# A graph network on one core: node products of the convolution and the message products on both row halves of TensorE, with moved stores, gathers and a bias add

## The chip, the cores and the metric

The kernel runs on one core of a Trainium2 chip. A core has five engines with instruction streams of their own: TensorE (PE), VectorE (DVE), ScalarE (ACT), GpSimd (POOL) and SyncE (SP). They wait for each other by semaphores. The metric is the device time of one launch in microseconds, as the median of several runs; the differences that are spoken of here are some tens of microseconds out of 7,470.

## The reference, cut to what matters

N = 12,500 nodes with D = 64 values each and 212,500 edges, which are sorted by their destination. Four layers follow each other; each takes the normalised nodes and adds its result to x.

```python
h = maximum(layernorm(x), 0); x = x + edge_mlp(h, edge_attr_64)     # softplus, two hidden layers, summed by dst; adds h too
h = maximum(layernorm(x), 0); x = x + ggnn(h, edge_type)            # msg = A[type] @ h[src], summed by dst, then a GRU
h = maximum(layernorm(x), 0); x = x + interaction(h, edge_attr_8)   # 8 bases per edge
h = maximum(layernorm(x), 0)
def sage(x, W_l, b, W_r):
    mean = segment_sum(x[src], dst) / clip(count, 1)
    return mean @ W_l + b + x @ W_r
h = relu(sage(h, W1_l, b1, W1_r))                                   # 64 -> 128
x = x + sage(h, W2_l, b2, W2_r)                                     # 128 -> 64
```

The change touches two places: the message products of the second layer, for each node h @ A[type] for all 8 types (64 x 512 values), and the last layer with its two convolutions.

## The kernel before, in words

All five engines run one hand-written program; each engine's order is the order in which its block of the code issues, and semaphores alone tie the engines together. Its stages, with the times of the profile: the edge network of layer 1 (up to 1432 us), the message stage (1432 to 1597), the edges of layer 2 with the GRU (to 3700), the edges of layer 3 (to 5953), the first sweep of the convolution (to 6773) and the second (to the end).

**Message stage.** Nodes stand in blocks of 128. A step j covers four blocks (`GB`): `turn_sums` and the sums of layer 1 (`sums_step`, L2219 to L2234) bring a finished sum to VectorE, which adds it to x (L1411) and then normalises two steps at once (L1421 and what follows, `norm_pair`). `turn_rows` (L2238) transposes four normalised blocks into 64 rows of a PSUM bank, `lift_rows` (L1926, ScalarE) copies them to `hT`, and `messages` (L2247) multiplies each block, 64 rows deep, by `w_typ`, 512 columns wide. `hT` has 128 rows in this stage, of which the lower 64 are constants: a row of ones and zeros; the rows of `w_typ` that answer to them are cleared by GpSimd at the start. Each product has a bank of its own and a semaphore wait on the step before. VectorE and ScalarE empty the banks, and SyncE stores the rows to HBM as `tab_msg`, from which the edges of layer 2 gather.

**Convolution sweep.** Both convolutions run as a loop of turns (`each_turn`, JD = 17 dense turns, numbered from 0 on TensorE). In a turn `dense(s_, i)` multiplies 98 node blocks by a strip of the adjacency matrix (L2546 whole and L2551 two blocks in the two column halves, both fp8). Between the blocks stand, at numbers from the table `STEPS`, the steps for one node group of 256 nodes each: `turn_own` (L2428, transposes the group's own rows into bank 0), `conv1` (L2453 with the summed rows and `w_c1l`, 64 deep; L2454 with the own rows and `w_c1r`, 65 deep, the 65th being the bias), `turn_hid` (L2463) and `conv2` (L2471). There are two or three such groups in a turn (`slots_of`), 49 in all; some of the last stand behind turn 17, where no dense work is left. Chunks of far edges, those outside of the strips, enter by `sum_far` (L2494), eight in a turn, each from four gathers of GpSimd (`gather_far`, L1089) and a mask that VectorE makes. 131 chunks (`NGC`) make a sweep, and GpSimd runs at most eight (`GATS`) ahead of TensorE. The few edges that fit nowhere are the rest: `gather_rest` (L1077, four gathers) stands ahead of the far gathers in GpSimd's row, needs a list that VectorE and SyncE prepare, and is used by `sum_rest` (L2505) behind the first dense turn.

**One group through the engines.** ScalarE (`conv_chain`) lifts the own rows to `hT` (L2080), issues the load of the next group's own rows, lifts the W_r half of conv1 (bank 1, columns 256 on), applies relu in place to the hidden rows (L2087) that VectorE has made of sum, count and own part (`hidden`), lifts the transposed hidden rows (L2089) and issues two stores, `tab_q` (L2091) and `q_parts` (L2093). These wait for VectorE's `rows_q`. The next group's lift stands behind them in ScalarE's row. `tab_q` is what the second sweep gathers.

**Start of the first sweep.** VectorE adds the output bias to all node blocks (L1843, `x` += `b_out`, 128 x 6272 values), then makes the masks of the far chunks (`mask_far`, L1769 among it) and then enters the turns.

Of the kernel before, what the change touches and what calls it, by code (L numbers as in the profile page):

```python
# [13 lines left out]
P128 = 128  # L14
# [38 lines left out]
def build_gnn(nc, t, out, n_nodes, chunks, np_nodes):  # L53
# [32 lines left out]
    with ctx:  # L86
# [135 lines left out]
        w_c1l = sb("w_c1l", [D, H])  # L222
        w_c1r = sb("w_c1r", [D + 1, H])
# [16 lines left out]
        assert PW * ITERS * P128 == NBAS * CH * CE and 2 * PW <= CE  # L240
        squares_nb = scr[:, 0:NB * D].rearrange("p (b c) -> p b c", b=NB)
# [123 lines left out]
        conv_of = Flow("conv", turned=2, lifted=2, formed=2, shaped=2, mixed=1, ordered=4, settled=1, stored=32)  # L365
# [236 lines left out]
        def chunk_loop(eng, stages, kind=None, base_lag=0, per=1, nodes=None, side=()):  # L602
# [70 lines left out]
            (w_typ[0:D, :], t["A_T"]), *((tab[SG * SN:NP, :], t["x"][SG * SN:NP, :]) for tab in (tab_u, tab_v, tab_h, tab_q)),  # L673
# [5 lines left out]
            (w_c1r[D:D + 1, :], t["c1_b"]),  # L679
# [7 lines left out]
                        (conv_of, w_c1l[:, :], t["c1_Wl"]), (out_of, w_c2[:, D:2 * D], t["c2_Wr"])]  # L687
        FIRST_ADJ = [(w_pp1[0:D, :], t["pp_W1"]), (w_c1r[0:D, :], t["c1_Wr"]), (w_c2[:, 0:D], t["c2_Wl"])]
        ALL_LOADED = 16 * (len(LOADS) + 1)
        N_CONSTS = 26  # L690
# [229 lines left out]
        def _(pool):  # L920
# [28 lines left out]
            for tile_, value in ((ones[:, :], 1.0), (ones_b[:, :], 1.0), (eps_c[:, :], EPS),  # L949
                                 (hT[D:P128, :, :], 0.0), (w_typ[D:P128, :], 0.0), (w_l0n[D:P128, :], 0.0), (hT[D:D + 1, :, :], 1.0),  # L950
# [131 lines left out]
            def gather_far(s_, table):  # L1082

                for k in range(NGC):
# [11 lines left out]
            gather_far(0, tab_h)  # L1096
            pool.wait_ge(conv_of.sems["stored"], NSEQ * conv_of.adds["stored"] + 16)
            gather_rest(1, tab_q)
            gather_far(1, tab_q)


        @block.vector
        def _(dve):
# [719 lines left out]
            def conv_turn(s_):  # L1823

                def turn(i, even):
# [17 lines left out]
            order(nc.vector.tensor_tensor(x[:, 0:NBS, :], x[:, 0:NBS, :], b_out.unsqueeze(1).to_broadcast([P128, NBS, D]), ALU.add))  # L1843
# [9 lines left out]
        def _(act):  # L1853
# [219 lines left out]

            def conv_chain(i, even):
                for slot in slots_of(i) if isinstance(i, int) else range(SLOTS):
                    t_, g = turn_of(i, slot), group_of(i, slot)
# [13 lines left out]
                    taken(conv_of, "settled", 0, t_)  # L2090
                    act.dma_start(tab_q[bass.ds(g * SN, SN), :].rearrange("(k p) c -> p k c", p=P128), rows_o) \  # L2091
                       .then_inc(f.sems["stored"], 16)
                    act.dma_start(q_parts[:, bass.ds(g * SB, SB), :], q_three).then_inc(f.sems["stored"], 16)  # L2093
# [543 lines left out]
```

## Time and profile before

| | |
|---|---|
| time before, median of 3 runs | 7469.97 us (7462.54 to 7474.29) |
| the profiled execution | 7463.71 us |
| its span | 7462.2 us |
| mean granted clock of TensorE | 0.875 of full speed |
| busy share of the span: TensorE, VectorE, GpSimd, ScalarE | 88%, 67%, 67%, 42% |
| first sweep of the convolution | 5953 to 6773 us |
| second sweep | 6773 to 7462 us |

The busy shares are means over stages with different limits, so they don't tell what an edit in one stage is worth. The granted clock is given as a share of full speed, which is 2.4 GHz; 0.5 is 1.2 GHz. A row of a timeline gives start and length in microseconds, the engine, the line, the operation, what it writes and reads, and how many such instructions stand together; in brackets the idle time ahead of it and what ended it. An f32 product is two MATMUL records.

### The profile page before, as it was taken

The numbers are of one execution on the slowest core, as the hardware profiler recorded it, in microseconds if no ns is written. First come the engines' busy times: TensorE is split into PE (matmuls) and PEld (weight loads), VectorE is DVE, ScalarE is ACT, GpSimd is POOL, SyncE is SP. The second block draws the span as 40 slices with busy tenths as digits, with TensorE's granted clock in tenths as the row PEclk, the third lists the DMA queues.
The fourth block names the chain that finished last, engine by engine and source line by source line (L and its number), as shares of the span: only waits on it lengthen the run. The fifth ranks groups of instructions, "written<-read, shape, count | busy, mean of one in ns | idle before, by whom it ended". The sixth has DMA issues, their size and how long they took to land.

```text
span 7462.2 us, 163583 instructions
## 1 busy us (share of the span) xinstructions
PE 6579.3 (88%) x34776; PEld 3312.2 (44%) x34937; DVE 5031.1 (67%) x15475; ACT 3097.6 (42%) x5005; POOL 4977.7 (67%) x6108
## 2 busy tenths in 40 slices
PE   6999999966778787777769999999999899998998
PEld 4666666533333333333324444444444344443443
DVE  7777777647888888888846777777777743332222
ACT  4777777634555555555523333333333201110000
POOL 4545445337777777777757777777777577664776
PEclk9999999975665656666679999999999999998999
DMA  4333333332232323332322222222222266665765
GB/s 128 107 106 107 106 106 107 98 133 83 85 90 85 92 83 90 89 89 84 91 50 61 62 61 63 61 62 62 61 63 61 55 186 182 182 180 167 200 196 157
DMA packets 774173, 769.90 MB, mean 103 GB/s; under 512 B 242632, under 2 KB 585733, under 8 KB 773957
## 3 DMA queue, kind: packets, MB, share of 16 engines
q1 hardware_dynamic: 575701, 589.32, 25.5%
q0 software_dynamic: 147776, 160.99, 10.6%
q10 hardware_dynamic: 50544, 17.90, 1.0%
q8 instruction: 54, 0.88, 0.0%
q14 instruction: 98, 0.80, 0.0%
HBM read 581.18 MB, written 187.29 MB: 103 GB/s over the span
## 4 chain that ended last, share of the span: by engine, by line
PE 56%; POOL 20%; issue 10%; DVE 8%; SPq 3%; DMA 1%; ACT 1%; DVEq 1%; POOLq 0%; ACTq 0%; another core or an unknown queue 0%
POOL zone L1050 15%; PE ps L2386 8%; PE ps L2546 7%; PE ps L2194 6%; PE ps L2176 5%; PE ps L2201 5%; POOL zone L1089 4%; PE ps L2378 4%; PE ps L2551 4%; PE ps L2405 2%; DVE zone L1366 2%; PE ps L2192 2%; PE ps L2371 2%; PE ps L2367 2%; PE ps L2396 1%
## 5 line engine op out<-in xcount | busy, mean ns | idle before, releaser
L1050 POOL DMA_INDIRECT zone<-tab_msg,zone x1664 | 1637.9, 984 | 522.3 <-issue 514.1
L1050 POOL DMA_INDIRECT zone<-tab_u,src_i x1664 | 1601.9, 963 | 562.0 <-issue 548.6
L1366 DVE TENSOR_TENSOR zone<-ps,zone 128x512 f32<-128x512 f32 x1664 | 1067.9, 686 | 450.6 <-PE ps L2378 232.5
L2015 ACT ACTIVATE zone<-ps 128x792 fp8e4<-128x792 f32 x1200 | 967.1, 829 | 880.8 <-PE ps L2350 863.5
L2350 PE MATMUL ps<-zone 128*128 128x396 bf16 x2400 | 932.2, 478 | 284.1 <-DVE zone L1652 151.2
L2176 PE MATMUL ps<-zone 128*128 128x64 f32 (+1 forms) x6656 | 830.2, 282 | 183.2 <-DMA zone<-tab_msg,zone 163.5
L1652 DVE TENSOR_SCALAR zone<-tT,zone 128x392 bf16<-128x392 f16 x2400 | 969.6, 404 | 0.0
L2176 PEld LDWEIGHTS ps<-zone 128*128 128x128 f32 (+1 forms) x6656 | 753.0, 196 | 329.7 <-issue 284.5
L2386 PE MATMUL ps<-zone,w_bas 128*64 128x512 f32 x3328 | 897.7, 618 | 0.0
L2546 PE MATMUL ps<-zone 128*128 128x512 fp8e4 x3332 | 841.9, 382 | 26.4 <-DMA zone<-adj 16.1
L1331 DVE SCALAR_TENSOR_TENSOR zone<-zone,ps 128x512 f32<-128x512 f32 x832 | 566.9, 687 | 274.7 <-ACT zone L1916 174.4
L2041 ACT ACTIVATE zone<-ps 64x512 f32<-64x512 f32 x832 | 491.7, 591 | 493.2 <-PE ps L2371 483.8
L1650 DVE TENSOR_SCALAR zone<-tT,zone 128x128 bf16<-128x128 f16 x2400 | 658.1, 274 | 3.3
L1089 POOL DMA_INDIRECT zone<-tab_h,src_i x524 | 503.8, 961 | 202.6 <-issue 143.7
L1914 ACT ACTIVATE zone<-ps 128x512 f32<-128x512 f32 x832 | 496.8, 597 | 281.5 <-PE ps L2201 227.5
L1089 POOL DMA_INDIRECT zone<-tab_q,src_i x524 | 500.3, 955 | 159.7 <-issue 158.2
L2350 PEld LDWEIGHTS ps<-zone 128*128 128x128 bf16 x2400 | 237.3, 111 | 823.4 <-ACT zone L2015 329.0
L2378 PE MATMUL ps<-zone 128*128 128x512 bf16 x1503 | 492.8, 385 | 98.5 <-DVE zone L1366 91.7
L1916 ACT ACTIVATE zone<-zone 128x512 f32<-128x512 f32 x832 | 524.4, 630 | 26.4
L1783 DVE TENSOR_TENSOR acc<-acc,ps 64x64 f32 x524 | 114.6, 219 | 600.7 <-PE ps L2494 523.9
L2194 PE MATMUL ps<-w_l0m,zone 128*128 128x128 f32 x3328 | 481.9, 288 | 0.0
L1001 POOL TENSOR_TENSOR zone<-zone 128x128 f32<-128x128 f32 x416 | 190.0, 457 | 411.8 <-DVE zone L1309 410.3
(320 smaller groups left out, 8876.1 us busy)
## 6 DMA issues: line engine op xcount, KB each, us to landing
zone<-adj SPq DMA_DIRECT2D x238, 768.0 KB
adj<-zone SPq DMA_DIRECT2D x150, 784.0 KB, 3.4
zone<-in_dst_row SPq DMA_DIRECT2D x832, 128.0 KB, 2.7
zone<-in_ea_T SPq DMA_DIRECT2D x416, 128.0 KB, 2.6
zone<-src_lin SPq DMA_DIRECT2D x2448, 0.5 KB
zone<-adj SPq DMA_DIRECT2D x34, 896.0 KB
tab_msg<-zone SPq DMA_DIRECT2D x104, 256.0 KB, 2.1
zone<-tab_msg,zone POOLq DMA_INDIRECT x1664
```

Of the source, the lines that this page charges most:

```text
L1050: nc.gpsimd.indirect_dma_start(out=gat(e, u)[:, k, :], out_offset=None, in_=table, in_offset=bass.IndirectOffsetOnAxis(ap=numbers[:, c * T ...
L1089: nc.gpsimd.indirect_dma_start(out=gat_c[:, number % GATS, n, :], out_offset=None, in_=table, in_offset=bass.IndirectOffsetOnAxis(ap=src_i ...
L1366: nc.vector.tensor_tensor(zed[:, b % SL, :], bank(2 + b % 2), inter[:, u % 2, b % 2, :], ALU.mult) \
L1650: nc.vector.tensor_scalar(hot_lo[w % HOTS], iota_h[:, 0:P128], codes[:, w:w + 1], None, ALU.is_equal)
L1652: nc.vector.tensor_scalar(hot_hi[w % HOTS][:, 0:CW], iota_rows[:, :, 0:WIDE], codes[:, GW + w:GW + w + 1], None, ALU.is_equal) \
L2015: nc.scalar.activation(staging[m][:, :, at_ * 2 * WN:(at_ + 1) * 2 * WN].rearrange("p b (w d) -> p w b d", w=2), pair_[:, :, 0:CX].rearran ...
L2176: last = mm(bank(banks[u % len(banks)])[0:width, 0:W], values(u)[:, k, :], sel(e, u)[:, k, :], start=k == 0, stop=k == TL - 1)
L2194: last = mm(out_[:, k, :], hid1[:, u % 2, k * P128:(k + 1) * P128], w_l0m[:, :], start=False, stop=k == TL - 1)
L2350: mm(bank(4 + w % 4)[:, 0:CX], hot_lo[w % HOTS], hot_hi[w % HOTS], start=True, stop=True) \
L2378: mm(bank(2 + b % 2), pair[:, b, :], bas[:, u, :], start=True, stop=True).then_inc(bas_spread, 1)
L2386: mm(bank(4)[(b % 2) * D:(b % 2 + 1) * D, :], w_bas[:, b // 2, :], zed[:, b % SL, :], start=b < 2, stop=b >= NBAS - 2).then_inc(weighed, 1)
L2546: mm(bank(4 + even).rearrange("p (s d) -> p s d", d=SUB), xp(b, 0, 2 * D), a_buf(c)[:, :, b - CUTS[c], :], start=b == 0, stop=b == NBS - 1)
```

## The change

**Messages.** A second copy of A is loaded to rows 64 to 127 of `w_typ`. `turn_rows` sends even blocks by transpose to rows 0 to 63 of the bank and odd blocks by a product with the identity to rows 64 to 127 (a plain product, as the transposed rows end in the other half); `lift_rows` copies 128 x 256 instead of 64 x 512; `messages` multiplies from alternate halves and waits once for each pair of banks.

**Convolution products.** `w_c1l` and `w_c1r` become one tile `w_c1`, W_l in rows 0 to 63 and W_r in rows 64 to 127; the bias moves to `b_c1`. `turn_own` is a product with the identity into rows 64 to 127 of bank 0, `conv1` takes sums from the upper half into bank 1 and own rows from the lower half into bank 0. The relu goes into the lift of the transposed hidden rows, with the bias as that activation's own; `turn_hid` waits for VectorE directly.

**Stores, gathers, bias add.** Behind turn 17 the two stores of a group are issued after the next group's lift (`store_q`). The far gathers of the first eight chunks of sweep 2 are issued ahead of the rest gathers. The bias add goes in four pieces into VectorE's first turn.

```diff
-        w_c1l = sb("w_c1l", [D, H])
-        w_c1r = sb("w_c1r", [D + 1, H])
+        w_c1 = sb("w_c1", [P128, H])
+        b_c1 = sb("b_c1", [P128, 1])
...
+        rows_T = ring_mem[:, 11 * CE:12 * CE].rearrange("p (s c) -> p s c", s=2)
...
-            (w_typ[0:D, :], t["A_T"]), *(...)
+            (w_typ[0:D, :], t["A_T"]), (w_typ[D:P128, :], t["A_T"]), *(...)
...
+            gather_far(0, tab_h, 0, NGC)
             pool.wait_ge(conv_of.sems["stored"], NSEQ * conv_of.adds["stored"] + 16)
+            gather_far(1, tab_q, 0, GATS)
             gather_rest(1, tab_q)
-            gather_far(1, tab_q)
+            gather_far(1, tab_q, GATS, NGC)
...
+                        if s_ == 0 and isinstance(i, int) and i == 1 and u < 4:
+                            b0, b1 = u * NBS // 4, (u + 1) * NBS // 4
+                            order(nc.vector.tensor_tensor(x[:, b0:b1, :], x[:, b0:b1, :],
+                                                          b_out.unsqueeze(1).to_broadcast([P128, b1 - b0, D]), ALU.add))
...
             dve.wait_ge(x_ahead, 32)
-            order(nc.vector.tensor_tensor(x[:, 0:NBS, :], x[:, 0:NBS, :], b_out.unsqueeze(1).to_broadcast([P128, NBS, D]), ALU.add))
             mask_far()
...
-                nc.scalar.activation(hT[0:D, j % 2, :], bank(2 + j % 2)[0:D, :], ACT.Copy).then_inc(rows_lifted, 1)
+                nc.scalar.activation(rows_T[:, j % 2, :], bank(2 + j % 2)[:, 0:2 * P128], ACT.Copy).then_inc(rows_lifted, 1)
...
             def conv_chain(i, even):
...
-                    nc.scalar.activation(hT[0:D, 0, 0:SN], bank(0)[0:D, 0:SN], ACT.Copy).then_inc(f.sems["lifted"], 1)
+                    nc.scalar.activation(hT[D:P128, 0, 0:SN], bank(0)[D:P128, 0:SN], ACT.Copy).then_inc(f.sems["lifted"], 1)
+                    if before is not None:
+                        store_q(turn_of(i, before), group_of(i, before))
...
-                    nc.scalar.activation(self_part, by_block(bank(1)[:, SB * H:2 * SB * H]), ACT.Copy) \
+                    nc.scalar.activation(self_part, by_block(bank(0)[:, SB * H:2 * SB * H]), ACT.Copy) \
                         .then_inc(f.sems["shaped"], 1)
-                    wait_flow(act, f, "mixed", 0, t_)
-                    nc.scalar.activation(hidn, hidn, ACT.Relu).then_inc(f.sems["shaped"], 1)
                     wait_flow(act, f, "turned", 0, t_, 1)
-                    nc.scalar.activation(tT[:, 0, 0:SN], bank(0)[:, 0:SN], ACT.Copy).then_inc(f.sems["lifted"], 1)
...
+                    nc.scalar.activation(tT[:, 0, 0:SN], bank(0)[:, 0:SN], ACT.Relu, bias=b_c1[:, 0:1]) \
+                        .then_inc(f.sems["lifted"], 1)
+                    if at_end:
+                        before = slot
+                    else:
+                        store_q(t_, group_of(i, slot))
...
+                    to = bank(2 + j % 2)[half(k), k // 2 * P128:(k // 2 + 1) * P128]
+                    if k % 2 == 0:
+                        last = nc.tensor.transpose(to, h[:, j * GB + k, :], ident[:, :])
+                    else:
+                        last = mm(to, h[:, j * GB + k, :], ident[:, :], start=True, stop=True)
...
+                    if j >= 1 and k % 2 == 0:
+                        pe.wait_ge(msg_settled, (j - 1) * GB + k + 2)
+                    mm(bank(4 + k), rows_T[half(k), j % 2, k // 2 * P128:(k // 2 + 1) * P128], w_typ[half(k), :],
+                       start=True, stop=True).then_inc(msg_formed, 1)
...
-                    last = nc.tensor.transpose(bank(0)[0:D, k * P128:(k + 1) * P128], own_rows[slot][:, k, :], ident[:, :])
+                    last = mm(bank(0)[D:P128, k * P128:(k + 1) * P128], own_rows[slot][:, k, :], ident[:, :], start=True, stop=True)
...
-                    mm(bank(1)[:, cols], sums_at(i, slot, k), w_c1l[:, :], start=True, stop=True)
-                    last = mm(bank(1)[:, SN + k * P128:SN + (k + 1) * P128], hT[0:D + 1, 0, cols], w_c1r[:, :],
+                    mm(bank(1)[:, cols], sums_at(i, slot, k), w_c1[0:D, :], start=True, stop=True)
+                    last = mm(bank(0)[:, SN + k * P128:SN + (k + 1) * P128], hT[D:P128, 0, cols], w_c1[D:P128, :],
                               start=True, stop=True)
```

What TensorE's row holds of one message step, before (sums and their transposes, the transposes of the rows, the products):

```order
L2219 MATMUL ps<-acc,w_l0o 65x512
L2221 MATMUL ps<-zone 65x512 x3
L2234 MATMUL ps<-ident,acc 128x65 x4
L2243 MATMUL ps<-ident,zone 64x128 x4
L2252 MATMUL ps<-zone,hT 128x512 x4
```

And the same step of TensorE with the change:

```order
L2236 MATMUL ps<-acc,w_l0o 65x512
L2238 MATMUL ps<-zone 65x512 x3
L2251 MATMUL ps<-ident,acc 128x65 x4
L2262 MATMUL ps<-ident,zone 64x128
L2264 MATMUL ps<-ident,zone 64x128
L2262 MATMUL ps<-ident,zone 64x128
L2264 MATMUL ps<-ident,zone 64x128
L2272 MATMUL ps<-zone 128x512 x4
```

The order of the step stays; two of the four transposes are now plain products (L2264), and the four products read `rows_T` instead of `hT`.

TensorE's row in a dense turn of the first sweep, from `turn_own` to `conv1` of one group, before:

```order
L2428 MATMUL ps<-ident,zone 64x128 x2
L2546 MATMUL ps<-zone 128x512 x6
L2551 MATMUL ps<-zone 64x512 x12
L2546 MATMUL ps<-zone 128x512 x2
L2453 MATMUL ps<-w_c1l,zone 128x128
L2454 MATMUL ps<-w_c1r,hT 128x128
L2453 MATMUL ps<-w_c1l,zone 128x128
L2454 MATMUL ps<-w_c1r,hT 128x128
L2546 MATMUL ps<-zone 128x512 x3
```

And with the change (`w_c` stands for `w_c1`):

```order
L2448 MATMUL ps<-ident,zone 64x128 x2
L2566 MATMUL ps<-zone 128x512 x6
L2571 MATMUL ps<-zone 64x512 x12
L2566 MATMUL ps<-zone 128x512 x2
L2473 MATMUL ps<-w_c,zone 128x128
L2474 MATMUL ps<-w_c,hT 128x128
L2473 MATMUL ps<-w_c,zone 128x128
L2474 MATMUL ps<-w_c,hT 128x128
L2566 MATMUL ps<-zone 128x512 x3
```

Nothing moves here: the products keep their places, and only the rows that they read and the banks that they write are others.

GpSimd's row between the sweeps, before (L1089 far gathers, L1077 rest gathers):

```order
L1089 DMA zone<-tab_h,src_i 128x64 x524
L1071 UNCONDITIONAL_BRANCH
L1073 UNCONDITIONAL_BRANCH
L1073 ISA
L1077 DMA zone<-tab_q,idx 128x64 x4
L1073 REGISTER_ALU
L1073 COMPARE_AND_BRANCH
L1071 REGISTER_ALU
L1071 COMPARE_AND_BRANCH
L1089 DMA zone<-tab_q,src_i 128x64 x524
```

And with the change:

```order
L1090 DMA zone<-tab_h,src_i 128x64 x524
L1090 DMA zone<-tab_q,src_i 128x64 x32
L1072 UNCONDITIONAL_BRANCH
L1074 UNCONDITIONAL_BRANCH
L1074 ISA
L1078 DMA zone<-tab_q,idx 128x64 x4
L1074 REGISTER_ALU
L1074 COMPARE_AND_BRANCH
L1072 REGISTER_ALU
L1072 COMPARE_AND_BRANCH
L1090 DMA zone<-tab_q,src_i 128x64 x492
```

Thirty-two far gathers, the first eight chunks of the second sweep, have moved ahead of the loop with the four rest gathers; the other 492 stay behind it.

## Rows read from the trace of the kernel before

**Rows 1.** Timeline, TensorE, one message step; start us, length us, engine, line, operation
```profile
1508.42 1.02 PE L2219 MATMUL ps<-acc,w_l0o 128*65 128x512 f32 x2
...
1510.61 3.60 PE L2252 MATMUL ps<-zone,hT 128*128 128x512 f32 x8
1514.05 1.02 PE L2219 MATMUL ps<-acc,w_l0o 128*65 128x512 f32 x2
```

**Rows 2.** Timeline, VectorE, the first operation of three normalisations
```profile
1462.33 0.69 DVE L1421 TENSOR_REDUCE mean<-x_nodes 128x8 f32<-128x512 f32 x1
...
1471.65 0.69 DVE L1421 TENSOR_REDUCE mean<-x_nodes 128x8 f32<-128x512 f32 x1
...
1571.43 0.69 DVE L1421 TENSOR_REDUCE mean<-x_nodes 128x8 f32<-128x512 f32 x1
```

**Rows 3.** Windows: stretch, length, busy PE PEld DVE ACT POOL, clock, DMA, GB/s
```profile
6006.50:6013.00 6.50, 6.41 (x30) 2.68 (x31) 4.96 (x9) 0.38 (x1) 4.98 (x6) 0.57 0.18 35
6678.33:6723.40 45.07, 45.07 (x310) 22.09 (x310) 16.53 (x54) 4.98 (x13) 12.62 (x13) 1.00 0.64 169
6723.00:6773.00 50.00, 22.85 (x94) 14.99 (x90) 15.76 (x48) 6.86 (x18) 0.00 (x0) 0.56 0.12 34
```

**Rows 4.** Page, costliest groups, far gathers: busy, mean ns | idle before, releaser
```profile
L1089 POOL DMA_INDIRECT zone<-tab_q,src_i x524 | 500.3, 955 | 159.7 <-issue 158.2
```

**Rows 5.** Timeline, end of the second sweep, GpSimd and TensorE
```profile
7446.46 0.94 POOL L1089 DMA_INDIRECT zone<-tab_q,src_i  x1 [0.30 <-issue]
...
7436.71 1.70 PE L2551 MATMUL ps<-zone 128*64 128x512 fp8e4 x14
...
7451.42 0.70 PE L2494 MATMUL ps<-zone 128*64 128x64 f32 x8 [6.46 <-DMA zone<-tab_q,src_i]
```

**Rows 6.** Timeline, behind the last dense turn, TensorE and ScalarE, one group
```profile
6737.70 0.63 PE L2428 MATMUL ps<-ident,zone 128*64 128x128 f32 x2
6741.21 0.76 PE L2453 MATMUL ps<-w_c1l,zone 64*128 64x128 f32 x2 [2.88 <-ACT hT L2080]
...
6747.94 0.63 PE L2428 MATMUL ps<-ident,zone 128*64 128x128 f32 x2
...
6745.24 0.42 ACT L2087 ACTIVATE zone<-zone 128x256 f32<-128x256 f32 x1 [0.68 <-DVE zone L1728]
```

**Rows 7.** Timeline, TensorE, third layer: two products in column halves
```profile
4504.91 1.08 PE L2386 MATMUL ps<-zone,w_bas 128*64 128x512 f32 x4
```

**Rows 8.** Timeline, start of the first sweep: VectorE, GpSimd, TensorE
```profile
5997.29 6.69 DVE L1843 TENSOR_TENSOR x_nodes<-x_nodes,zone 128x6272 f32<-128x6272 f32 x1
...
5998.13 6.67 POOL L1089 DMA_INDIRECT zone<-tab_h,src_i  x1 [0.30 <-issue]
...
6006.59 0.69 PE L2494 MATMUL ps<-zone 128*64 128x64 f32 x8 [7.40 <-DVE zone L1769]
```

**Rows 9.** Timeline, TensorE, one group's steps within a dense turn
```profile
6663.12 0.38 PE L2428 MATMUL ps<-ident,zone 128*64 128x128 f32 x2
...
6664.73 1.49 PE L2551 MATMUL ps<-zone 128*64 128x512 fp8e4 x12
...
6666.68 0.49 PE L2453 MATMUL ps<-w_c1l,hT 64*128 64x128 f32 x2
6667.10 0.49 PE L2454 MATMUL ps<-w_c1r,hT 65*128 65x128 f32 x2
...
6668.26 0.81 PE L2546 MATMUL ps<-zone 128*128 128x512 fp8e4 x3
...
6674.43 0.61 PE L2471 MATMUL ps<-w_c,tT 128*128 128x128 f32 x4
```

**Rows 10.** Timeline, start of the second sweep: SyncE, GpSimd, TensorE
```profile
6773.02 1.30 SPq L910 DMA_DIRECT2D zone<-q_parts  x3
...
6782.74 0.94 POOL L1077 DMA_INDIRECT zone<-tab_q,idx  x1 [85.95 <-DVE zone L1692]
...
6811.97 0.63 PE L2505 MATMUL ps<-zone 128*64 128x64 f32 x8
```

More of the change, by code:

```diff
@@ L364, in build_gnn @@
         sum_of = Flow("sum", staged=1, formed=1, ordered=17, settled=1, stored=16)
-        conv_of = Flow("conv", turned=2, lifted=2, formed=2, shaped=2, mixed=1, ordered=4, settled=1, stored=32)
+        conv_of = Flow("conv", turned=2, lifted=2, formed=2, shaped=1, mixed=1, ordered=4, settled=1, stored=32)
         out_of = Flow("out", turned=1, settled=1, stored=16)
@@ L672, in build_gnn @@
             (w_l0o[:, 0:D], t["L0_W3"]), (b_l0o[:, 0:D], t["L0_b3"].to_broadcast([P128, D])),
-            (w_typ[0:D, :], t["A_T"]), *((tab[SG * SN:NP, :], t["x"][SG * SN:NP, :]) for tab in (tab_u, tab_v, tab_h, tab_q)),
+            (w_typ[0:D, :], t["A_T"]), (w_typ[D:P128, :], t["A_T"]), *((tab[SG * SN:NP, :], t["x"][SG * SN:NP, :]) for tab in (tab_u, tab_v, tab_h, tab_q)),
             (w_hh[0:D, 0:2 * D], t["w_hh_T"][:, 0:2 * D]), (w_hh[0:D, 3 * D:4 * D], t["w_hh_T"][:, 2 * D:3 * D]),
@@ L949, in _ @@
             for tile_, value in ((ones[:, :], 1.0), (ones_b[:, :], 1.0), (eps_c[:, :], EPS),
[L950 removed]
+                                 (hT[D:P128, :, :], 0.0), (w_l0n[D:P128, :], 0.0), (hT[D:D + 1, :, :], 1.0),
                                  (tT[D:D + 1, :, :], 1.0), (w_l0o[:, D:D + 1], 0.0), (b_l0o[:, D:D + 1], 1.0),
@@ L1080, in gather_rest, with gather_far @@
                             ).then_inc(rest_in[s_], 16)
-            def gather_far(s_, table):
-                for k in range(NGC):
+            def gather_far(s_, table, first, last):
+                for k in range(first, last):
                     number = s_ * NGC + k
@@ L2072, in take_far, with store_q @@
                 return nc.scalar.activation(far_sum, acc[0:D, bass.ds(group_of(i, slot) * SN, SN)], ACT.Copy)
-            def conv_chain(i, even):
-                for slot in slots_of(i) if isinstance(i, int) else range(SLOTS):
-                    t_, g = turn_of(i, slot), group_of(i, slot)
+            def store_q(t_, g):
+                taken(conv_of, "settled", 0, t_)
+                act.dma_start(tab_q[bass.ds(g * SN, SN), :].rearrange("(k p) c -> p k c", p=P128), rows_o) \
+                   .then_inc(f.sems["stored"], 16)
+                act.dma_start(q_parts[:, bass.ds(g * SB, SB), :], q_three).then_inc(f.sems["stored"], 16)
+            def conv_chain(i, even):
+                at_end = isinstance(i, int) and i >= JD
+                slots = slots_of(i) if isinstance(i, int) else range(SLOTS)
+                before = None
+                for slot in slots:
+                    t_ = turn_of(i, slot)
                     if slot == 2:
@@ L2083, in conv_chain @@
                     wait_flow(act, f, "formed", 0, t_)
-                    nc.scalar.activation(self_part, by_block(bank(1)[:, SB * H:2 * SB * H]), ACT.Copy) \
+                    nc.scalar.activation(self_part, by_block(bank(0)[:, SB * H:2 * SB * H]), ACT.Copy) \
                         .then_inc(f.sems["shaped"], 1)
-                    wait_flow(act, f, "mixed", 0, t_)
-                    nc.scalar.activation(hidn, hidn, ACT.Relu).then_inc(f.sems["shaped"], 1)
                     wait_flow(act, f, "turned", 0, t_, 1)
-                    nc.scalar.activation(tT[:, 0, 0:SN], bank(0)[:, 0:SN], ACT.Copy).then_inc(f.sems["lifted"], 1)
[L2090 to L2093, printed above, removed]
+                    nc.scalar.activation(tT[:, 0, 0:SN], bank(0)[:, 0:SN], ACT.Relu, bias=b_c1[:, 0:1]) \
[4 more added lines that the diff above has]
+                        store_q(t_, group_of(i, slot))
+                if before is not None:
+                    store_q(turn_of(i, before), group_of(i, before))
             def out_chain(i, even):
@@ L2249, in messages @@
                 for k in range(GB):
-                    if j >= 1:
-                        pe.wait_ge(msg_settled, (j - 1) * GB + k + 1)
-                    mm(bank(4 + k), hT[:, j % 2, k * P128:(k + 1) * P128], w_typ[:, :], start=True, stop=True) \
-                        .then_inc(msg_formed, 1)
+                    if j >= 1 and k % 2 == 0:
+                        pe.wait_ge(msg_settled, (j - 1) * GB + k + 2)
+                    mm(bank(4 + k), rows_T[half(k), j % 2, k // 2 * P128:(k // 2 + 1) * P128], w_typ[half(k), :],
+                       start=True, stop=True).then_inc(msg_formed, 1)
             pe.wait_ge(agg_added, P * CH + RING)
```

13 lines of the change are left out of this document (5 added, 8 removed).

## Prediction

> **What bounds the kernel now.** I read the busy shares by stretch first, then the timeline of each stretch that the diff touches. Four places matter. The edge stages between them are not changed, so they move as a block.
>
> In the message stage one step takes 5.63 us on TensorE without a gap: 2.19 us for sums and transposes, 3.44 for the eight passes of four message products [rows 1]. VectorE is close behind: before the messages fill the pipe, its normalisations, each of two steps, follow each other after 9.32 us [rows 2], because the next sums wait for its add. That is a second limit of 4.66 us a step.
>
> The first sweep of the convolution is TensorE's: a full turn keeps it busy for all of its 45.07 us [rows 3]. In the second, GpSimd is nearly even with it: 524 far gathers of (500.3 + 159.7) / 524 = 1.26 us each are 660 us [rows 4], and TensorE ends waiting for the last of them [rows 5].
>
> Between the sweeps stands a serial tail, in which TensorE, ScalarE and VectorE take turns and the granted clock is 0.56 [rows 3, 6].
>
> **Message products in halves.** Four products with 64 live rows become two pairs, one of each pair on rows 0 to 63, the other on rows 64 to 127. No row shows two row halves at once. The nearest shows column halves: two f32 products of 512 columns in 1.08 us [rows 7] where one takes 1.02 [rows 1]. The bounds for four products are 3.44 us (no overlap) and half of it, 1.72; I take 1.9, near the column case, which has the same type and width. Two identity products take the place of two transposes, a few tenths at most. TensorE's step would be 1.9 + 2.2 + 0.2 = 4.3 us, below VectorE's 4.66, so VectorE is late next, and this term hardly depends on how good the overlap is. From the fourth to the thirteenth normalisation there are nine intervals, 1571.43 - 1471.65 = 99.8 us now [rows 2]; 9 x 9.32 is 83.9, so 15.9 us less. Six steps follow that have messages but no sums. I give them 2 us in all: TensorE alone could give back six times 1.5, but the message stores, 1 MB a step, then come closer together. **Minus 18 us**, bounds -14 and -22. All edge work behind it hangs on the last of these stores and shifts with it. The second copy of w_typ costs one more SyncE issue at the start, while TensorE still waits for VectorE; one GpSimd memset less is worth half a microsecond: **-0.5**.
>
> **Bias add in pieces.** At the start of the first sweep the 6.69 us add L1843 stands ahead of the masks, and TensorE waits 7.40 us for these [rows 8]. Cut in four and put into the first turn, it leaves this path: 6.6 us, and 1.9 us of the 6.5 in which the granted clock is 0.57 after the wait [rows 3]. The price: a gather of GpSimd that fell into L1843 took 6.67 us [rows 8], where the mean is 0.955 [rows 4], and now four adds of about 1.7 us fall among the gathers of the first turn, when chunks arrive just as TensorE wants them (four gathers, a chunk, are 5.03 us; a turn of three groups has 45.07 / 8 = 5.6 for a chunk, the first turn less). I charge 4 of 6.7 us, with 0 and 6.7 as bounds. **Minus 4.5 us.** The Trainium skill (SBUF — State Buffer, section "SBUF: two separate sides") states an exclusive lock on the port pair that VectorE and GpSimd share; the one long gather agrees; by that rule all 6.7 would be charged and 1.8 us stay as the gain.
>
> **Node products.** The four conv1 products of a group take 6666.68 to 6668.26, 1.58 us for eight passes, 0.2 us each, while two more passes of the plain form cost (0.61 - 0.38) / 2 = 0.115 us each [rows 9]. Conv1 alternates a form of 64 rows with one of 65, so the array changes its form at each product. After, all four have 64 rows, in alternating halves: ideal 0.43 us plus 0.1 to 0.2 for coming and going, worst eight plain passes, 0.9, plus the same, 1.05. I take 0.8, between the two. Turning a group's own rows needs four passes for two, +0.23. So -0.78 + 0.23 = -0.55 a group, bounds -0.7 and -0.3. Of the 49 groups 45 lie in dense turns, on TensorE's path: a turn of three groups, 45.07 us [rows 3], would fall by 1.7 and still be longer than the 8 x 5.03 = 40.2 us that GpSimd needs for its chunks. **Minus 24 us** (-13 to -32). The relu that leaves ScalarE is hidden in the turns and counts in the tail alone.
>
> **Tail.** A group takes 6737.70 to 6747.94 = 10.24 us [rows 6]. With late stores the lift no longer waits for the rows and the two issues of the group before: of 2.88 us of TensorE idle some 0.6 stay, -2.3. The four products at half clock go from 2.9 to some 1.5 us, -1.4. The relu of 0.42 us goes, -0.45 with its hand-over; two more identity passes, +0.3. That is -3.9 a group. The first group has no store ahead of it (-1.6), the next two give 3.9 each, the last 1.9 only, because the stores at the end of turn 17 still stand ahead of it in ScalarE's row. **Minus 11 us** (-8 to -14).
>
> **Early far gathers.** When q is stored, SyncE issues its loads at 6773.02, but GpSimd starts at 6782.74, since its four rest gathers need VectorE's list [rows 10]. After, 32 far gathers come first, so GpSimd gains 9.5 us. But then the rest gathers stand behind them in its row: all 36 are issued by 6773 + 36 x 1.26 = 6818, and land some 4 us later (the one issued at 7446.46 is used at 7451.42 [rows 5]), at 6822. TensorE ends its first dense turn and asks for the rest sum at 6811.97 [rows 10]. It idles some 10 us, warms up again (2 us), and GpSimd, with eight chunks out, stands still too until TensorE takes the first. From there TensorE is the bound: the end of its dense work, 7436.71 + 1.70 = 7438.4 less 3 us of waits in the turns, moves to 7447.5, and from there 16 us follow: 4.8 of VectorE's block ahead of the last far sum, whose start in [rows 5] is 10.8 us from the end, and the hand-overs. That is 7463.5 to 7465.5 against 7462.2. **Plus 2.5 us**, bounds -4 (a stall of 4 us) and +7.
>
> **Sum.** -18 - 0.5 - 4.5 - 24 - 11 + 2.5 = -55.5. The profiled execution took 7463.71 us, so 7408; the median of the three runs, 7469.97, is 6.3 us above it, and I forecast the median: 7414.
>
> **Rivals.** (1) *Row halves of f32 don't run at once.* For it: no row shows them. Against it: column halves do. Then messages are a little slower (+3), conv1 takes 1.05 us (-13), the tail gives 9: 7470 + 3 - 0.5 - 4.5 - 13 - 9 + 2.5 = 7448. (2) *Each change of the half costs what the change from 64 to 65 rows costs now*, (1.58 - 8 x 0.115) / 4 = 0.17 us a product. Place: the message step, which turns from 3.44 to 4.1 us with no overlap, +17 over 26 steps; conv1 keeps its 1.58 and the turns add 0.23 x 45 = +10; the tail gives 8: 7470 + 17 - 0.5 - 4.5 + 10 - 8 + 2.5 = 7486, slower. It decides where the change of half eats the overlap, from about 0.1 us a product on. Against it: twelve half products of L2551, in alternating column halves, show 1.49 us [rows 9], 0.12 each. The Trainium skill (TensorEngine Tiling (Array Packing), "Key Properties") says that changing the tiling mode drains the array, not changing the tile alone; by that this rival falls, and the dear passes of conv1 today agree with the first half of the sentence. (3) *The early gathers do what they say*: the rest sum is there in time, sweep 2 stays GpSimd's and ends 9 us earlier, and conv1 reaches 0.65 (-31): 7395.
>
> **Chances.** Forecast 0.66, (1) 0.13, (2) 0.05, (3) 0.16. Range 7388 to 7446: it leaves out (2), half of (1) and the far end of (3). 0.2% is 15 us, about what a measurement can tell from no change. Faster by more: the forecast, (3) and over half of (1), 0.91; same 0.05; slower 0.04.
>
> **What would show it.** A message step near 4.7 us with TensorE waiting for VectorE's add; conv1 below 0.9 us; dense turns of 43.4; tail groups of some 6.3; TensorE idle for some 10 us behind the first dense turn of sweep 2, ended by a gather of tab_q, and no wait for the last far gather. I am wrong if conv1 stays above 1.2 us, if the message step stays above 5, or if that stall is missing.

## The result and the profile after

The changed kernel takes 7405.59 us (median of four runs, 7402.64 to 7414.55) beside 7470.68 us: a ratio of 0.9916, 95% interval 0.9899 to 0.9934. It is faster by 65 us, and by 55.5 us from one profiled span to the other. The forecast was a median of 7414 us, and 55.5 us less than the profiled execution of before.

The page of the changed kernel, its head and its busy shares:

```profile
span 7406.7 us, 164037 instructions
PE 6552.2 (88%) x35087; PEld 3274.1 (44%) x35087; DVE 5031.9 (68%) x15478; ACT 3071.1 (41%) x4956; POOL 4983.3 (67%) x6107
```

The shares hardly move, and they could not tell where the time went. Four marks in TensorE's timeline can: its first sum product of the message stage, the first product of gathered messages, the first dense product of each sweep. The stretches between them:

| stretch | before | after | difference |
|---|---|---|---|
| start to the first sum product | 1432.7 | 1431.4 | -1.3 |
| message stage, to the first gathered messages | 172.8 | 157.7 | -15.1 |
| edges of layers 2 and 3 | 4355.7 | 4357.3 | +1.6 |
| first sweep, with its tail | 815.8 | 777.4 | -38.5 |
| second sweep, to the end | 685.1 | 683.0 | -2.2 |

**The message stage.** TensorE's timeline after, one step, which answers to [rows 1] (start, length, engine, line, operation, operands, records):

```profile
1507.76 1.07 PE L2236 MATMUL ps<-acc,w_l0o 128*65 128x512 f32 x2
...
1509.57 0.27 PE L2262 MATMUL ps<-ident,zone 128*64 128x128 f32 x1
1509.77 0.43 PE L2264 MATMUL ps<-ident,zone 128*64 128x128 f32 x2
1510.13 0.30 PE L2262 MATMUL ps<-ident,zone 128*64 128x128 f32 x1
1510.36 0.43 PE L2264 MATMUL ps<-ident,zone 128*64 128x128 f32 x2
1510.72 1.99 PE L2272 MATMUL ps<-zone 64*128 64x512 f32 x8
1512.64 1.07 PE L2236 MATMUL ps<-acc,w_l0o 128*65 128x512 f32 x2
```

A step is 1512.64 - 1507.76 = 4.88 us, where it was 5.63. The eight passes of the products take 1.92 where they took 3.44. But the four turns of the rows take 1509.57 to 1510.72, 1.15 us, where four transposes took 0.43, and no bracket stands behind any row: no idle time of TensorE shows in the step.

**conv1 in a dense turn**, TensorE's timeline after, which answers to [rows 9]:

```profile
6643.31 0.37 PE L2473 MATMUL ps<-w_c,zone 64*128 64x128 f32 x1
6643.32 0.37 PE L2474 MATMUL ps<-w_c,hT 64*128 64x128 f32 x1
6643.53 0.27 PE L2473 MATMUL ps<-w_c,zone 64*128 64x128 f32 x1
6643.53 0.27 PE L2474 MATMUL ps<-w_c,hT 64*128 64x128 f32 x1
...
6643.96 0.82 PE L2566 MATMUL ps<-zone 128*128 128x512 fp8e4 x3
```

A pass of the sums (rows 0 to 63) and one of the own rows (64 to 127) start within 0.01 us of each other. That is what no row of before showed: two row halves at work at once. The four products take 0.65 us for 1.58.

**The tail**, TensorE's timeline after, which answers to [rows 6]:

```profile
6687.06 1.06 PE L2448 MATMUL ps<-ident,zone 128*64 128x128 f32 x4
...
6693.64 1.12 PE L2448 MATMUL ps<-ident,zone 128*64 128x128 f32 x4
6695.47 0.55 PE L2473 MATMUL ps<-w_c,zone 64*128 64x128 f32 x1 [0.71 <-ACT hT L2094]
...
6700.28 1.12 PE L2448 MATMUL ps<-ident,zone 128*64 128x128 f32 x4
...
6707.02 1.12 PE L2448 MATMUL ps<-ident,zone 128*64 128x128 f32 x4
6710.75 0.55 PE L2473 MATMUL ps<-w_c,hT 64*128 64x128 f32 x1 [2.62 <-ACT hT L2094]
...
6723.72 5.30 PE L2566 MATMUL ps<-zone 128*128 128x512 fp8e4 x12 [8.09 <-DMA zone<-q_parts]
```

A group takes 6.64 us for 10.24, and the wait for the lift is 0.71 for 2.88; the last group still waits 2.62.

**The second sweep**, GpSimd and TensorE, which answers to [rows 5] and [rows 10]:

```profile
6767.68 1.11 PE L2525 MATMUL ps<-zone 128*64 128x64 f32 x8 [7.65 <-DMA zone<-tab_q,idx]
...
6773.16 1.19 POOL L1090 DMA_INDIRECT zone<-tab_q,src_i  x1 [7.07 <-PE ps L2514]
...
7383.71 1.70 PE L2571 MATMUL ps<-zone 128*64 128x512 fp8e4 x14
...
7391.20 0.94 POOL L1090 DMA_INDIRECT zone<-tab_q,src_i  x1 [0.30 <-issue]
...
7395.92 0.69 PE L2514 MATMUL ps<-zone 128*64 128x64 f32 x8 [6.44 <-DMA zone<-tab_q,src_i]
```

The stall behind the first dense turn is there, and GpSimd stands still through it for 7.07 us. But TensorE still ends in a wait for the last far gather, as before.

### The profile page after: what moved, and what is told of

Same layout as the page of the kernel before. It is cut to its first block, busy times and chain, and to the rows that moved or that the text cites. A ratio compares the mean times of both kernels' runs of the same rounds, so it can differ in the third digit from the quotient of the medians.

```text
span 7406.7 us, 164037 instructions
## 1 busy us (share of the span) xinstructions
PE 6552.2 (88%) x35087; PEld 3274.1 (44%) x35087; DVE 5031.9 (68%) x15478; ACT 3071.1 (41%) x4956; POOL 4983.3 (67%) x6107
## 4 chain that ended last, share of the span: by engine, by line
PE 59%; POOL 18%; issue 9%; DVE 8%; SPq 3%; DMA 1%; ACT 1%; DVEq 1%; POOLq 0%; ACTq 0%
POOL zone L1051 15%; PE ps L2566 9%; PE ps L2406 9%; PE ps L2211 6%; PE ps L2193 5%; PE ps L2218 5%; PE ps L2571 4%; PE ps L2398 4%; POOL zone L1090 2%; PE ps L2425 2%; PE ps L2209 2%; PE ps L2391 2%; PE ps L2387 2%; PE ps L2416 1%; DVE zone L1368 1%
## 5 line engine op out<-in xcount | busy, mean ns | idle before, releaser
L2398 PE MATMUL ps<-zone 128*128 128x512 bf16 x1664 | 529.9, 386 | 83.7 <-DVE zone L1368 82.1
```

What stands on the lines that cost most here:

```text
L2398: mm(bank(2 + b % 2), pair[:, b, :], bas[:, u, :], start=True, stop=True).then_inc(bas_spread, 1)
```

## The experiments

Each kernel is the changed one with one edit, but for e12, the kernel before, and e10, which has four. Stretches are those of the table, read from each run's own trace.

**One kernel against itself.** First, how far a stretch can be trusted.

> The changed kernel itself once more on the same chip, as the other side of the comparison: 7406 us as before, and the stretches 157.7, 777.4 and 683.0 again within 2 us. If the stretches of single runs scatter more than that, the differences of 2 to 6 us between single runs would show nothing.

Measured: 7404.61 us (7402.89 to 7407.52); stretches 158.5, 776.1 and 683.3, within 1.3 us of the first trace. The edge stretch, which no edit touches, goes from 4349.5 to 4361.7 us over the traces. But this pair is closer than the other traces are. Where no edit touches it, the message stage lies between 155.8 and 158.5 us in eight traces, the first sweep between 776.1 and 777.4 in six, and the second sweep with eight early chunks between 682.9 and 685.4 in seven, with 689.4 in an eighth (e5). A difference in one trace counts below only as far as it leaves these ranges; the whole time, which goes from 7402.6 to 7414.6 us in the changed kernel alone, can't tell 5 us.

> The kernel before once more, for a second trace of it: its profiled execution took 7463.71 us, 7 us under the median of its runs, so the difference of the two profiled executions, 55.5 us, is smaller than that of the medians, 65.1. If the edge stages scatter (from the first product of gathered messages to the first dense product of sweep 1: 4355.7 us before, 4349.5 to 4361.7 in ten runs of the changed kernel and its variants), the message stage, 172.8, and the two sweeps, 815.8 and 685.1, come out the same within 2 us, and what the time is above 7463 stands in the edge stages. If instead a sweep or the message stage is longer here, the change gave more there than the first pair of traces shows.

Measured: the profiled execution took 7463.70 us again (stretches 172.4, 815.7, 686.4, edges 4354.4), and the seven timed ones 7470.45 to 7478.20. So the stretches hold, as the first part of the expectation has it, but there was nothing over 7464 us to find in this trace: what the timed executions of the kernel before take beyond that is in no trace.

**Are the halves at work at once, or was only the 65th row dear?**

> The changed kernel with both conv1 products on rows 0 to 63 of the array: still 64 rows deep each, still without the bias row, into the same banks, but no alternation of halves. If the two halves run at once, conv1 now takes eight plain passes of 0.115 us and the change of form on either side, about 1.0 us where the changed kernel shows 0.65, and the stretch from the first dense product of sweep 1 to that of sweep 2 grows from 777.4 by 45 x 0.35 and four times some 0.7 in the tail, to 796. If only the change from 64 to 65 rows was dear and the halves give nothing, conv1 stays at 0.65 and the stretch at 777.

```diff
-nc.scalar.activation(hT[D:P128, 0, 0:SN], bank(0)[D:P128, 0:SN], ACT.Copy)
+nc.scalar.activation(hT[0:D, 0, 0:SN], bank(0)[0:D, 0:SN], ACT.Copy)
...
-last = mm(bank(0)[D:P128, k * P128:(k + 1) * P128], own_rows[slot][:, k, :], ident[:, :], start=True, stop=True)
+last = mm(bank(0)[0:D, k * P128:(k + 1) * P128], own_rows[slot][:, k, :], ident[:, :], start=True, stop=True)
...
-last = mm(bank(0)[:, SN + k * P128:SN + (k + 1) * P128], hT[D:P128, 0, cols], w_c1[D:P128, :],
+last = mm(bank(0)[:, SN + k * P128:SN + (k + 1) * P128], hT[0:D, 0, cols], w_c1r[:, :],
```

`w_c1r` is a tile of its own on rows 0 to 63. TensorE's timeline of this kernel, conv1:

```profile
6651.49 0.49 PE L2474 MATMUL ps<-w_c,hT 64*128 64x128 f32 x2
6651.81 0.38 PE L2475 MATMUL ps<-w_c1r,hT 64*128 64x128 f32 x2
6652.04 0.38 PE L2474 MATMUL ps<-w_c,hT 64*128 64x128 f32 x2
6652.26 0.38 PE L2475 MATMUL ps<-w_c1r,hT 64*128 64x128 f32 x2
6652.58 0.82 PE L2567 MATMUL ps<-zone 128*128 128x512 fp8e4 x3
```

1.09 us, and the sweep grows to 798.1: the overlap is worth 20.7 us of the sweep, 3.0 of them in the tail (39.6 us for 36.7). From 1.58 to 1.09 is what alternating 64 and 65 rows cost, from 1.09 to 0.65 what the halves give. The time, 7427.9 us, says the same. Both kernels write the sums' and the own rows' products to two banks, so what one bank would do is not shown.

**The bias add.**

> The changed kernel with the bias add whole again, ahead of the masks. Looked at: from the first dense product of sweep 1 to the first turned rows of turn 2, 91.2 us before and 86.9 with the change, of which some 1.2 us are the cheaper conv1 of two groups. The prediction: the pieces give 4.5 us, so the stretch grows by 4.5, to 91.4. What the trace of the changed kernel shows (TensorE waits 2.16 us for a group's hidden rows and 1.29 us for a gather in turn 1): the pieces give 3, so 90.0. In both cases TensorE waits some 7.4 us for the masks.

The edit puts the whole add ahead of `mask_far()` again. The stretch to turn 2 came out at 90.56 for 86.93, and the sweep at 781.0 for 777.4, 3.6 us by this pair. But with the pieces in turn 1 the stretch to turn 2 goes from 85.5 to 87.0 over seven traces, so the pieces are worth 3.5 to 5.1 us, and the 4.5 of the forecast lies within. The whole time, 7409.7 us, can't tell.

> The changed kernel with the four pieces of the bias add in VectorE's third turn instead of its first, each behind the group steps of its place. The theory: the pieces cost 2.16 us of wait for hidden rows, some 0.9 of half clock behind it and 1.29 us of wait for a gather in turn 1, all because VectorE and GpSimd are just in time there; in turn 3 GpSimd is eight chunks ahead and nothing waits. From the first dense product of sweep 1 to the first turned rows of turn 2, 86.9 us with the change and 90.6 with the add whole, should come out at 82.7, and the stretch of sweep 1, 777.4, at 773. The rival (the pieces were free, and those waits have other causes): 86.9 and 777 stay.

```diff
-                        if s_ == 0 and isinstance(i, int) and i == 1 and u < 4:
...
                                 piece(i)
+                        if s_ == 0 and isinstance(i, int) and i == 3 and u < 4:
...
```

Measured: 81.6 to turn 2, and 773.6 for the first sweep, 2.5 to 3.8 less than with the pieces in turn 1. What the pieces cost there stands in the trace of the changed kernel (VectorE's piece, the gather beside it, TensorE's two waits):

```profile
5993.12 1.75 DVE L1840 TENSOR_TENSOR x_nodes<-x_nodes,zone 128x1536 f32<-128x1536 f32 x1
...
5993.37 2.32 POOL L1090 DMA_INDIRECT zone<-tab_h,src_i  x1 [0.30 <-issue]
...
5995.66 0.66 PE L2483 MATMUL ps<-ident,zone 128*128 128x128 f32 x2 [2.16 <-DVE zone L1730]
...
6027.33 0.45 PE L2514 MATMUL ps<-zone 128*64 128x64 f32 x8 [1.29 <-DMA zone<-tab_h,src_i]
```

The first piece makes the group's hidden rows late, and TensorE waits 2.16 us for them; with the pieces in turn 3 the wait is 0.47. To turn 2 that is 3.8 to 5.4 us less, around the 4.2 that were expected. But the gather's 1.3 us did not go: TensorE waits 1.26 us for a gather in the turn to which the pieces moved. So GpSimd is not far enough ahead there to take the stretched gathers, and that half of the expectation's reason falls.

Nor did the whole time get shorter: 7408.2 us. The second sweep, which the edit does not touch, took 689.4 us in this trace. Its far gathers were slower, here in the changed kernel, in this one, in e2 and in e10 (two early chunks; e10 has the pieces in turn 3 too; busy us, mean ns, idle time before):

```profile
L1090 POOL DMA_INDIRECT zone<-tab_q,src_i x524 | 501.2, 956 | 230.5 <-issue 155.2
L1090 POOL DMA_INDIRECT zone<-tab_q,src_i x524 | 506.0, 966 | 231.7 <-issue 155.5
L1090 POOL DMA_INDIRECT zone<-tab_q,src_i x524 | 501.7, 957 | 223.7 <-issue 156.7
L1090 POOL DMA_INDIRECT zone<-tab_q,src_i x524 | 504.4, 963 | 221.6 <-issue 157.0
```

In the eleven traces without the pieces in turn 3 they take 500.1 to 502.2 us. So the later place gains in the first sweep and, in both traces that have it, comes with slower gathers in the second. Why is not shown.

**Messages.**

> The changed kernel with the message stage of before: four transposes, products on full 128 rows. Looked at: from the first to the last message product's neighbours, that is from TensorE's first sum product (1432.7 before, 1431.4 with the change) to the first product of gathered messages (1605.5 before, 1589.1 with the change): 172.8 and 157.7. The theory: halves in the message stage are worth the whole difference of 15.1 us, and the stretch comes back to 172.8; the steps take 5.63 again. A rival (the start-up, an earlier first sum by 1.3 us and nothing else outside of the steps) would leave part of it.

The edit is the message part of the diff, undone. Measured: 170.5 us, so 12.9 of the 15.1 come back, 12.0 to 14.7 by all traces of the stage. The steps take 5.63 us again. In this run the stage began at full clock: its first sum product took 1.04 us, where before it took 1.94, and its first step 1.53 us for 3.01. That is where most of the other 2 us are likeliest. The time is 7426.0 us, 20 more than the changed kernel's. In this trace 12.9 of them lie in the stage, 4.4 in the edges and 2.8 ahead of the stage, where traces of unchanged code differ as much; whether the edit has a part in these is not shown.

> The changed kernel with the four turns of a message step in another order: the two transposes, then the two plain products, instead of in alternation. In the changed kernel these take 1.16 us a step, 0.205 from a transpose to the product behind it and 0.36 from a product to the next, where two passes of one kind take 0.115 each. The theory, that each change between transposing and plain products costs some 0.1 to 0.14 us: 1.16 falls to 0.9, the step from 4.88 to 4.64, just below VectorE's 4.66, and the stretch from the first sum product to the first gathered messages from 157.7 to 154. The rival (the change of half costs it, or the product with the identity itself): 1.16 and 157.7 stay.

```diff
-                for k in range(GB):
+                for k in (0, 2, 1, 3):
```

TensorE's timeline of this kernel, one step's turns and products:

```profile
1476.79 0.38 PE L2262 MATMUL ps<-ident,zone 128*64 128x128 f32 x2
1477.11 0.65 PE L2264 MATMUL ps<-ident,zone 128*64 128x128 f32 x4
1477.69 1.99 PE L2272 MATMUL ps<-zone 64*128 64x512 f32 x8
1479.69 1.07 PE L2236 MATMUL ps<-acc,w_l0o 128*65 128x512 f32 x2
```

The turns take 0.90 us for 1.15, and the stage 152.7 for 157.7. The same six records in another order cost 0.25 us less. The order has two changes fewer between transposing and plain products, but also two changes fewer of the half that they write, since transposes write rows 0 to 63 and products rows 64 to 127. So this run does not tell the kind from the half, though the expectation names the half as the rival that it rules out. Only products of another type speak against the half: twelve fp8 products in alternating column halves take 1.49 us [rows 9]. The steps now go 4.62 and 4.70 in turn, 9.32 a pair, which is the pair of VectorE's normalisations in [rows 2], and VectorE waits 2.13 us a pair for the sums, as it does in the trace of before while the pipe fills. So the loop of VectorE's add and the next sums is reached here. The whole time, 7409.7 us, does not show the 5 us.

**The tail's stores.**

> The changed kernel with the two stores of a group issued at once also behind turn 17, as before the change. A group takes 10.24 us there before and 6.64 with the change. The theory: the late stores give 2.3 of it, the products and the relu the rest, so a group takes 8.9 here, and the stretch of sweep 1 grows by 1.6 + 2 x 2.3 = 6, from 777.4 to 783. The rival (the stores' wait is covered by VectorE's rows anyway): 6.64 and 777 stay.

Edit: `at_end = False`. TensorE's timeline of this kernel, two groups:

```profile
6688.54 1.12 PE L2448 MATMUL ps<-ident,zone 128*64 128x128 f32 x4
6691.92 0.55 PE L2473 MATMUL ps<-w_c,zone 64*128 64x128 f32 x1 [2.26 <-ACT hT L2094]
...
6696.73 1.12 PE L2448 MATMUL ps<-ident,zone 128*64 128x128 f32 x4
6700.47 0.55 PE L2473 MATMUL ps<-w_c,hT 64*128 64x128 f32 x1 [2.62 <-ACT hT L2094]
```

A group takes 8.19 and 8.55, and the tail from its first turned rows to the second sweep 39.8 us, beside 36.7 with late stores and 47.4 before. So late stores give 3.2 us of the tail, not 6: the wait for the lift is 2.26 and 2.62 us here, 0.71 and 0.56 with late stores, and 2.88 and 3.11 before. The rest of the change, the cheaper products and the relu, gives the other 7.6; 3.0 of them are the overlap by e3's tail, what the relu alone gives is not shown. The sweep was 779.7, the whole time 7406.2 us.

**The early gathers.**

> The changed kernel with one part undone: the four rest gathers of the second sweep stand ahead of all 524 far gathers again. Looked at: the stretch from TensorE's first dense product of the second sweep to the end, 685.1 us before and 683.0 us with the change. The prediction's theory (the early gathers make TensorE the bound and cost 2.5 us): the stretch gets shorter, to 680.5, and the time falls by 2.5. The rival, from the trace of the changed kernel, where GpSimd issues its last gather at 7391.20 and TensorE waits 6.44 us for it: GpSimd is the bound either way, it loses 9.5 us at the start and no longer stands still for 7.07 us, so the stretch grows back to about 685 and the time by 2. Both expect that TensorE's wait of 7.65 us behind the first dense turn is gone.

Edit: `gather_rest(1, tab_q)` ahead of `gather_far(1, tab_q, 0, NGC)`. Measured: 684.8 us, which is the rival's 685 and not the 680.5 of the theory. TensorE's wait behind the first dense turn is gone, and its wait for the last far gather, 6.52 us, is still there. So GpSimd is the bound either way. What the early gathers gain, 1.8 us by this pair, is not resolved: 684.8 lies within the 682.9 to 689.4 us of the traces that have them. The whole time, 7406.5 us, can't tell either.

> The changed kernel with two chunks (eight far gathers, 10 us of GpSimd) instead of eight ahead of the rest gathers. VectorE's list is there 9.7 us after GpSimd starts, so GpSimd should neither wait for it nor stand still later, and the rest sum should be there when TensorE asks for it some 35 us after its first dense product. If GpSimd is the bound, the stretch from the first dense product of the second sweep to the end falls by the 7.07 us that it stood still, from 683.0 to 676. If TensorE is the bound, it falls by its wait of 7.65 and the clock that follows it, some 10 us, to 673. If the early gathers gained nothing at all, it is 685 as before the change.

```diff
-            gather_far(1, tab_q, 0, GATS)
+            gather_far(1, tab_q, 0, 2)
             gather_rest(1, tab_q)
-            gather_far(1, tab_q, GATS, NGC)
+            gather_far(1, tab_q, 2, NGC)
```

Measured: 677.1 us, 5.9 less than with eight chunks and near the 676 that were expected with GpSimd as the bound; 7398.04 us (7392.68 to 7402.31). GpSimd's waits for TensorE in the list of waits (us in total, times, longest), in the changed kernel and then in this one:

```profile
POOL zone L1090 <- PE ps L2514: 11.1, 14, 7.1
```

```profile
POOL zone L1090 <- PE ps L2514: 2.4, 8, 0.3
```

From GpSimd's first gather of the sweep to its last it is 663.7 us before, 663.6 with the rest first, 671.4 with eight chunks ahead of it and 665.2 with two. The eight start 9.5 us earlier and stand still for 7.07; the two start as early and don't.

**All four better places together.**

> The changed kernel with four edits that the runs so far point to: two chunks of far gathers instead of eight ahead of the rest gathers, the bias pieces in turn 3, the message turns in the order transpose, transpose, product, product, and the last stores of turn 17 behind the first lift of turn 18. If the stretches add up, the time is that of the changed kernel less 5.9 (second sweep, 683.0 to 677.1), 3.8 (first sweep, 777.4 to 773.6), 5.0 (message stage, 157.7 to 152.7) and 1.9 (the 2.62 us wait of the last group for its lift falls to 0.7), in all 16.6 us less. The rival is that one of these gains is given back in another stage, as the edge stages between are paced by gathers: then 8 us or less.

Measured: 7391.35 us (7389.70 to 7403.34) beside 7404.61 of the changed kernel on the same chip; to the kernel before 0.9902 (0.9887 to 0.9917). Stretches: 151.2, 771.0, 679.5. The message stage and the first sweep give what was expected; of the 5.9 us in the second sweep 3.7 stay. Against e2, which has the same two early chunks, the second sweep is 2.4 us longer and GpSimd's far gathers 2.7 us (504.4 for 501.7), so what is missing stands in the gathers, as in e5. The message stage began at full clock here (first step 1.53 us for 3.01), which is some 1.5 us of its gain and likely not the edits' doing. All in all 13 of the 16.6 us.

## Why the prediction was right, point by point

| term | forecast | measured |
|---|---|---|
| messages | -18 | -15.1 (undone alone: 12.0 to 14.7) |
| start | -0.5 | not to be told: the first sum product starts between 1430.9 and 1436.3 in the traces |
| bias add | -4.5 | -3.6 by one pair of traces, -3.5 to -5.1 by all |
| node products | -24 | -24.1, what is left of the sweep's 38.5 after the two beside it |
| tail | -11 | -10.8 |
| early gathers | +2.5 | -2.2 (undone alone: 1.8, within the scatter) |

The sum, -55.5, is that of the two spans to the decimal, and that is luck in part: the messages gave 2.9 us less than forecast, and the early gathers, whose mechanism was wrong, made up for it. By the medians the gain is 65, since most of the timed executions of the kernel before are slower than both of its profiled ones.

**Messages: right size, wrong limit.** The products took 1.92 us for the 1.9 of the forecast. The step that failed is "two identity products take the place of two transposes, a few tenths at most": 0.72 us. Six passes at 0.115 would be 0.7 in all, so 0.25 more than before; the rest, 0.46, is put down to the alternation, of which e7 gives 0.25 back. With it TensorE's step is 4.88 us and not 4.3, above VectorE's 4.66, so TensorE stayed the bound, and the step near 4.7 us with a wait for VectorE's add did not show. The limit of 9.32 a pair was real; e7 reaches it.

**Node products: right.** A group gives 0.54 us (a dense turn of three groups, from own rows to own rows, 45.20 before and 43.59 after) for 0.55. 45 groups make that 24.3 us. Both parts were off and nearly cancel: conv1 0.65 us where I took 0.8, the own rows 0.53 to 0.58 for 0.22, so 0.33 more where I took 0.23. The rivals (1) and (2) fall with the first rows of conv1 and with e3. The Trainium skill (TensorEngine Tiling (Array Packing), "Key Properties") says that a change of the tile alone doesn't drain the array; the passes of conv1 follow each other at 0.11 us in alternating halves, which agrees.

**Bias add: right size, wrong split of the price.** Without any price the term is 8.9 us (e4's 90.56 to turn 2 less e5's 81.6) where I took 8.5: I read 1.9 us of half clock behind the wait, but the same steps, from L2494 to L2453, took 6.74 us there and 4.17 one turn later, 2.57 less. The charge of 4 us came out as 3.8 to 5.4, but it is not the one I named. The four gathers beside the pieces took 2.32, 2.78, 2.93 and 2.69 us, 7.0 more than four of 0.94. So the lock that the Trainium skill states (SBUF — State Buffer, "SBUF: two separate sides") takes its full price on GpSimd, as the rule has it; TensorE saw 1.3 us of that as one wait for a gather. The dearer part was VectorE's own delay of the hidden rows, a wait of 2.14 to 2.19 us in every trace with both the pieces in turn 1 and conv1 in halves, which I had not charged at all.

**Tail: right sum, wrong split.** By groups I had 1.6, 3.9, 3.9 and 1.9 us; the traces show 1.5, 3.6, 3.75 and 1.9. The stores' share of the middle groups was 1.55 and 1.8 and not 2.3, and in e8 the first group gains 1.5 without any late store, so the products and the relu have the larger share.

**Early gathers: wrong mechanism, and by the trace the wrong sign.** The first half of the working holds. All 36 gathers were to land at 6822; on the clock of before (SyncE's loads at 6773.02 and 6719.52) the rest sum starts at 6821.2, TensorE waits 7.65 us, and GpSimd stands still. The step that failed is "from there TensorE is the bound", with its "less 3 us of waits in the turns". TensorE's dense work ended at 7385.4, which is 7438.9 on the clock of before, where it had ended already before, and not at 7447.5. The list of TensorE's waits in the second sweep of the kernel before shows what I left out (us in total, times, longest):

```profile
PE ps L2494 <- DMA zone<-tab_q,src_i: 14.9, 6, 6.5
PE ps L2494 <- issue: 5.9, 16, 0.6
```

The same list after, without a row "issue":

```profile
PE ps L2514 <- DMA zone<-tab_q,src_i: 10.5, 3, 6.4
PE ps L2525 <- DMA zone<-tab_q,idx: 7.6, 1, 7.6
```

Of the 14.9 us I had counted the 3.0 that lie within the turns. "issue" stands for idle time in which the engine waits for nothing that the profile shows. The 5.9 us in 16 such waits of `sum_far` look like waits for gathers too: they are there in both kernels in which GpSimd starts late (5.1 us in 18 with the rest first), 0.6 in 2 and 2.1 in 6 with two chunks ahead (e2, e10), and gone with eight (1.1 in 4 in e5). That is a pattern over the runs and no proof. By it TensorE had some 9 us to give (3.0 and 5.9), and its stall of 7.65 us with the slower clock behind it took about that. GpSimd stayed the bound, and the sweep ended 2.2 us earlier; the wait for the last far gather, which was to be gone, stayed at 6.44 us. Rival (3) had the bound right but not the stall, which it left out; without the stall (two chunks) the sweep gives 8.1 us.

**Left open.** Why the timed executions of the kernel before scatter from 7457.5 to 7478.2 us, most of them above its two profiled ones. Whether the kind or the half of the message turns costs time when it alternates. And why the gathers of the second sweep are slower where the bias pieces stand in turn 3.

## What to carry to other kernels

Two products that fill half of the array's rows each ran at once here when they alternated halves (they wrote different banks; one bank was not tried), and it paid to keep all of them to one form: the odd 65th row cost 0.49 us a group and the lack of overlap 0.44. Where a transfer is moved ahead of another, look at who needs the one that now stands behind, and move only as much as fits before that one's input is ready. A row "issue" in a list of waits, in many short waits of an instruction that has a semaphore, may be waits for data: compare it between kernels before leaving it out of the sum. And a stage that an edit does not touch can still come out longer with it, as in e5: compare all stretches of a trace and the whole time, not only the stretch that was meant.

## What the hardware showed that I had not expected

- Transposes into one half and plain products into the other, in alternation: six records in 1.15 us, grouped in 0.90, so some 0.12 us a change of kind and half together.
- Two conv1 passes in different row halves start 0.00 to 0.01 us apart in the dense turns, and pairs follow at 0.11 us once they run, the pace of single passes.
- An edge stage that no edit touches differs by up to 12 us between traces (4349.5 to 4361.7 us), which is more than most terms of this change; only the other stretches of a trace could size them.
